# Node rows of a graph kernel's first two hops, loaded and stored four tiles at a time

## The chip, the cores and the metric

The kernel runs on one core of a Trainium2 chip. A core has five engines that work side by side and meet only at semaphores: TensorE (matmuls and transposes, PE in the profile), VectorE (DVE), ScalarE (ACT), GpSimd (POOL) and SyncE (SP). Here SP does nothing but issue DMAs, and POOL issues the gathers, whose row numbers come from a table. All DMAs are moved by 16 DMA engines; those that SP issues stand in one queue (q1 in the profile), those of POOL in another (q0). The metric is the device time of one execution in microseconds, lower is better.

## The reference

Two layers of a graph network on 50,000 nodes with 256 features and 25,000 edges (src to dst, with a weight each). The first is a residual of three convolutions with batch norms, and a layer norm. The second, in which the change lies, takes the result `x` through three hops over the edges and combines the four arrays with four weights:

```
def spmm(v):
    return jax.ops.segment_sum(edge_val[:, None] * v[edge_col], edge_row, num_segments=n)
...
for _ in range(CONV_ORDER):          # 3
    h = spmm(h)
    hops.append(h)
X = jnp.stack([x] + hops, axis=2)
return jnp.einsum('nik,iok->no', X, weight)
...
x = _layernorm(x + _L1_gnn_ref(x, src, dst, edge_weight, L1_gnn_weight), axis=-1)
```

With half as many edges as nodes, most nodes get nothing in any hop. Their row of the output is layernorm(x + x W0), with no gather.

## The kernel before

The rows of `x` after the first layer lie in DRAM as `z_rows` (`zrow`), 260 floats a row of which 256 are features. The second layer is `hop_pass(k)`, called for k = 1, 2, 3 one after the other, each a program of its own for the five engines with a barrier at its end. A pass walks over 196 tiles of 128 edges, sorted by destination. The loops over the tiles are written out in Python, so every engine has a fixed order of instructions:

- POOL gathers the 128 source rows of tile u into `xs` (seven buffers, L1778).
- VectorE makes the matrix `mw` that sums edges of one destination (L1993); TensorE multiplies it with the gathered rows into `ps` (L1934); ScalarE copies the sums to `h` (L1860); SP stores `h` into `hop1` or `hop2` (L1811), from which the next hop gathers.

TensorE would be idle for much of that, so passes 1 and 2 also carry one tile of 128 *nodes* with each tile of edges: together 392 node tiles, all rows of the output. This is the class `NodeTiles`. For node tile u

- `load`: SP brings the 128 rows into `zin` (L1677);
- `turn`: TensorE transposes them in two pieces into `pT` (L1692), and ScalarE copies that to `zT` (L1707);
- `product`: TensorE multiplies with W0 into `pz` (L1700), one tile later than `turn`;
- `add`: VectorE adds `zin` to it into `t` (L1622), takes mean and variance, and ScalarE and VectorE make the scale (`TileNorm`);
- `norm`: ScalarE writes the normed tile to `o` (L1656), four tiles later than `turn`;
- `store`: SP stores `o` to the output (L1681), seven tiles later.

All of these have four buffers (`RING`). Load u waits for the add of tile u-4, which read the buffer last; `norm` waits for the store of tile u-4. After the last tile SP waits for the hop's stores, fetches the first and last rows of all tiles (L1825) for sums that cross tile borders, and only then issues the last seven stores of the output.

Pass 3 has no node tiles. It uses `TileNorm` too, with the names `o_ln`.

Of the kernel before, what the change touches and what calls it, by code (L numbers as in the profile page):

```python
# [8 lines left out]
ACT = mybir.ActivationFunctionType  # L9
# [5 lines left out]
P = 128  # L15
# [26 lines left out]
def build_program(nc, d):  # L42

    with ExitStack() as ctx:
# [15 lines left out]
        def sems(name, n=RING):  # L60
            return [sem(f"{name}{k}") for k in range(n)]
# [79 lines left out]
        class Scatter:  # L141

            def __init__(self, name, dest, rows, values, index):
                self.dest, self.rows, self.values, self.index = dest, rows, values, index
                self.put = sem(f"{name}_put")
# [1460 lines left out]


        class TileNorm:
            def __init__(self, c2, name):
                def tmp(x, shape):  # L1610
                    return c2.enter_context(nc.sbuf_tensor(f"{name}_{x}", shape, F32))
                self.t, self.o = tmp("t", [P, RING, F]), tmp("o", [P, RING, F])
                self.st, self.mv = tmp("st", [P, RING, 6]), tmp("mv", [P, RING, 2])
                self.pad = tmp("pad", [P, 1])
                self.sd, self.rs, self.nm = tmp("sd", [P, RING]), tmp("rs", [P, RING]), tmp("nm", [P, RING])
                self.add_done, self.st_done, self.mv_done, self.sd_done, self.r_done, self.rs_done, self.ready = [
                    sem(f"{name}_{x}") for x in ("add", "stats", "mv", "sd", "r", "rs", "normed")]
# [35 lines left out]

            def normed(self, act, u, r):
                act.wait_ge(self.rs_done, u + 1)
                nc.scalar.activation(self.o[:, r, :], self.t[:, r, :], ACT.Identity, bias=self.nm[:, r:r + 1], scale=self.rs[:, r:r + 1]).then_inc(self.ready, 1)  # L1656

        class NodeTiles:  # L1660
            def __init__(self, c2, name, base):
                def tmp(x, shape):
                    return c2.enter_context(nc.sbuf_tensor(f"{name}_{x}", shape, F32))
                self.base = base
                self.zin, self.zT = tmp("zin", [P, RING, F]), tmp("zT", [P, RING, 2, P])
                self.ln = TileNorm(c2, name)
                self.pT = [c2.enter_context(nc.psum_tensor(f"{name}_pT{x}", [P, 2, P], F32)) for x in range(2)]
                self.pz = [c2.enter_context(nc.psum_tensor(f"{name}_pz{x}", [P, F], F32)) for x in range(2)]
                self.t_done, self.zt_ready, self.mm_done = [sem(f"{name}_{x}") for x in ("T", "zT", "mm")]
                self.z_in, self.stored = sems(f"{name}_in"), sems(f"{name}_st")  # L1670
                self.src = zrow[:, 0:F].rearrange("(u p) f -> u p f", p=P)
                self.dst = d["out"].rearrange("(u p) f -> u p f", p=P)

            def load(self, sp, u, r, at):
                if at != 0:
                    sp.wait_ge(self.ln.add_done, u - 3)
                sp.dma_start(self.zin[:, r, :], self.src[u + self.base]).then_inc(self.z_in[r], 16)  # L1677

            def store(self, sp, u, r):
                sp.wait_ge(self.ln.ready, u + 1)  # L1680
                sp.dma_start(self.dst[bass.ds(u + self.base, 1), :, :].rearrange("a p f -> (a p) f"), self.ln.o[:, r, :]).then_inc(self.stored[r], 16)  # L1681

            def all_stored(self, sp):
                for r in range(RING):
                    sp.wait_ge(self.stored[r], 16 * EI)

            def turn(self, pe, u, r, i, at):
                pe.wait_ge(self.z_in[r], 16 * i + 16)
                if not (at == 0 and r < 2):
                    pe.wait_ge(self.zt_ready, u - 1)  # L1690
                for c in range(2):
                    last = pe.transpose(self.pT[r % 2][:, c, :], self.zin[:, r, P * c:P * c + P], ident[:])  # L1692
                last.then_inc(self.t_done, 1)

            def product(self, pe, u, r, waits):
# [12 lines left out]

            def add(self, dve, u, r, waits):
                dve.wait_ge(self.mm_done, u + 1)  # L1710
                self.ln.add(dve, u, r, self.pz[r % 2][:], self.zin[:, r, :], waits)

            def norm(self, act, u, r, waits):
                if waits is not None:
                    act.wait_ge(self.stored[r], waits)
                self.ln.normed(act, u, r)


        def hop_pass(k):
# [6 lines left out]
            with ExitStack() as c2:  # L1726
                def tmp(name, shape, dt=F32):
                    return c2.enter_context(nc.sbuf_tensor(f"h{k}_{name}", shape, dt))
# [8 lines left out]
                if k == 1:  # L1737
                    far, slot_read = tmp("far", [P, ET]), s("slot")
                if k < 3:
                    nodes = NodeTiles(c2, f"n{k}", (k - 1) * ET)  # L1740
                else:
                    ins = tmp("ins", [P, RING, 2, F])
                    zi = tmp("zi", [P, RING, ZW])
                    z_in = sems("h3_zin")
                    xT = tmp("xT", [P, RING, 8, P])
                    zs, sT, st_, so = tmp("zs", [H2, 2, ZW]), tmp("sT", [P, 2, 8, H2]), tmp("st", [H2, 2, F]), tmp("so", [H2, 2, F])
                    sst, smv, ssd, srs = tmp("sst", [H2, 2, 6]), tmp("smv", [H2, 2, 2]), tmp("ssd", [H2, 2]), tmp("srs", [H2, 2])
                    ln = TileNorm(c2, "o_ln")
                    pT = [c2.enter_context(nc.psum_tensor(f"h3_pT{b}", [P, 4, P], F32)) for b in range(2)]
                    pz = [c2.enter_context(nc.psum_tensor(f"h3_pz{b}", [P, F], F32)) for b in range(2)]  # L1750
                    ta_done, tb_done, xa_ready, xb_ready, mm_done = s("Ta"), s("Tb"), s("xa"), s("xb"), s("mm")
                    in3, done3 = sems("h3_in"), sems("h3_out")
                    s_z, s_turn, s_turned, s_mm, s_var, s_sd, s_o = s("s_z"), s("s_turn"), s("s_turned"), s("s_mm"), s("s_var"), s("s_sd"), s("s_o")
                    hops = [x.rearrange("(u p) f -> u p f", p=P) for x in (hop1, hop2)]
                with nc.Block() as block:
# [51 lines left out]
                    def _(sp):  # L1807
                        if k < 3:
                            def store(u):
                                sp.wait_ge(h_ready, u + 1)  # L1810
                                sp.dma_start(dest[u], h[:, u % R7, :]).then_inc(stored[u % R7], 16)  # L1811

                            for u in range(ET):
                                nodes.load(sp, u, u % RING, u // RING)
                                if u >= 3:
                                    store(u - 3)
                                if u >= 7:
                                    nodes.store(sp, u - 7, (u - 7) % RING)
                            for u in range(ET - 3, ET):
                                store(u)  # L1820
                            for r in range(R7):
# [1 line left out]
                            by_tile = to.rearrange("(h q p) f -> p q h f", h=2, p=P)  # L1823
                            for p, t in ((0, fr), (P - 1, lr)):
                                sp.dma_start(t[:], by_tile[p]).then_inc(s_in, 16)  # L1825
                            for u in range(ET - 7, ET):
                                nodes.store(sp, u, u % RING)
                            nodes.all_stored(sp)
                        else:
                            def boundary(u):  # L1830
# [20 lines left out]
                    def _(act):  # L1851
# [21 lines left out]
                        for u in range(ET):  # L1873
                            if u >= 1:
                                evacuate(u - 1)
                            if k < 3:
                                nodes.turned(act, u, u % RING, u // RING)
                                if u >= 3:
                                    nodes.ln.deviation(act, u - 3, (u - 3) % RING)
                                if u >= 4:  # L1880
                                    nodes.norm(act, u - 4, u % RING, 16 * (u // RING - 1) if u >= 8 else None)
                            else:
                                if u >= 3:
                                    ln.deviation(act, u - 3, (u - 3) % RING)
                                if u >= 4:
                                    norm(u - 4)
                                if u >= 1:
                                    turned(u - 1)
                        evacuate(ET - 1)
                        if k < 3:  # L1890
                            for u in range(ET - 3, ET):
                                nodes.ln.deviation(act, u, u % RING)
                            for u in range(ET - 4, ET):
                                nodes.norm(act, u, u % RING, 16 * (n4 - 1))
                        if k == 3:
                            turned(ET - 1)
                            for u in range(ET - 3, ET):
# [7 lines left out]
                    def _(pe):  # L1905
# [22 lines left out]
                        for u in range(ET):  # L1928
# [4 lines left out]
                            pe.wait_ge(got[u % R7], 16 * (u // R7) + 16)  # L1933
                            pe.matmul(ps[r][:], mw[:, r, :], xs[:, u % R7, 0:F], start=True, stop=True).then_inc(ps_ready, 1)  # L1934
                            if k < 3:
                                nodes.turn(pe, u, r, u // RING, u // RING)
                                if u >= 1:
                                    nodes.product(pe, u - 1, (u - 1) % RING, u >= 3)
                            else:
# [235 lines left out]
```

## Time and profile before

| | us |
|---|---|
| median of 3 runs | 4698.55 (4698.47 to 4700.15) |
| the profiled execution | 4712.13 |
| its span, first to last instruction | 4710.2 |
| hop 1, about | 2925 to 3337 |
| hop 2, about | 3337 to 3710 |
| hop 3, about | 3710 to 4710 |

The profile is of one execution on the chip. For each instruction it has the start, the duration, and what ended the idle time of its engine ahead of it. A wait is put down to the releaser that came last. The duration of an SP row (SPq) is that of the issue; the transfer itself runs on the DMA engines behind it, and its share of busy time is a mean over all 16 of them. TensorE's granted clock is given as a share of its full speed.

Two earlier stages move rows of nodes in groups of four tiles already, and are looked at for comparison. One, at about 540 to 920 us, loads `g_xr` in DMAs of 556 KB (4,448 bytes on each of 128 partitions) and stores it again, beside gathers of single tiles into `g_xo`. The other, the dense stage at about 2340 to 2920 us, has two loads and a store of 512 to 556 KB for each group.

### The profile page before, as it was taken

What the parts mean: (1) busy time and instruction counts of PE and PEld (TensorE: products, weight loads), DVE (VectorE), ACT (ScalarE), POOL (GpSimd) and SP (SyncE); (2) the same over time, 40 slices, a digit from 0 to 9 for tenths busy, and PEclk for the clock granted to TensorE, in tenths of its full rate; (3) what the DMA queues carried; (4) which work ended last, traced back from release to release, by engine and by line L of the source; (5) the groups of instructions that cost most, each with busy time, mean ns of one, the idle gap of its engine ahead of it and who ended that gap; (6) DMA issues with size and microseconds to landing.
All of it is one profiled execution on the core that took longest, in us unless ns stands there. A gap on an engine that the chain in (4) does not pass through costs nothing. (4 is left out here: it accounts for less than half of the span.)

```text
span 4710.2 us, 77141 instructions
## 1 busy us (share of the span) xinstructions
PE 3725.2 (79%) x17758; PEld 2883.2 (61%) x17758; DVE 2390.7 (51%) x11049; ACT 1971.9 (42%) x5298; POOL 2398.7 (51%) x2373
## 2 busy tenths in 40 slices
PE   3777667758766766776599998888799799999998
PEld 2233456646645645555377776666577588888887
DVE  4888400035533344554477776666577434443343
ACT  0055344424423422222066665666577433333332
POOL 0775445766567747677200001545455366666664
PEclk9899899979979978787699999999899899999999
DMA  3035899869868865555188887999688433333332
GB/s 121 12 45 131 266 395 386 273 179 270 254 159 215 244 176 169 150 166 158 52 275 284 283 280 250 270 267 272 194 253 249 147 115 114 113 116 115 114 114 83
DMA packets 634369, 910.16 MB, mean 193 GB/s; under 512 B 117761, under 2 KB 508336, under 8 KB 634026
## 3 DMA queue, kind: packets, MB, share of 16 engines
q1 hardware_dynamic: 524266, 682.21, 45.9%
q0 software_dynamic: 107424, 223.06, 17.7%
q8 instruction: 121, 1.98, 0.2%
q14 instruction: 206, 1.69, 0.1%
q10 hardware_dynamic: 2352, 1.21, 0.1%
HBM read 602.81 MB, written 349.88 MB: 202 GB/s over the span
## 5 line engine op out<-in xcount | busy, mean ns | idle before, releaser
L1915 PE MATMUL h_pz<-l1w,h_xT 128*128 128x256 f32 x3136 | 723.8, 384 | 1.5 <-issue 1.5
L1215 PE MATMUL a_ps<-a_xs,a_mw 128*128 128x257 f32 x1176 | 448.7, 469 | 337.0 <-issue 150.4
L1915 PEld LDWEIGHTS h_pz<-l1w,h_xT 128*128 128x128 f32 x3136 | 580.0, 190 | 86.6 <-issue 1.9
L1778 POOL DMA_INDIRECT h_xs<-z_rows,other x196 | 195.7, 998 | 808.0 <-DVE h_xs L1985 630.0
L745 PEld LDWEIGHTS a_pg<-a_ty 128*128 128x128 f32 x2352 | 508.0, 217 | 102.0 <-ACT a_ty L922 3.8
L745 PE MATMUL a_pg<-a_ty 128*128 128x260 f32 (+1 forms) x2352 | 557.3, 364 | 3.0 <-ACT a_ty L922 3.0
L1778 POOL DMA_INDIRECT h_xs<-hop,idxh x392 | 397.1, 1013 | 218.0 <-PE h_ps L1934 138.3
L829 POOL DMA_INDIRECT a_xs<-l_rows,idx x392 | 404.2, 1031 | 153.5 <-issue 103.6
L1215 PEld LDWEIGHTS a_ps<-a_xs,a_mw 128*128 128x128 f32 x1176 | 205.5, 218 | 409.0 <-issue 191.2
L1491 PE MATMUL z_pz<-hmap,z_xT 128*128 128x256 f32 x1568 | 418.6, 390 | 23.8 <-ACT z_xT L1541 22.1
L1700 PE MATMUL n_pz<-l1w,n_zT 128*128 128x256 f32 x1568 | 406.6, 382 | 0.0
L1934 PE MATMUL h_ps<-h_xs,h_mw 128*128 128x256 f32 x1176 | 355.5, 384 | 54.4 <-DMA h_xs<-hop,idxh 41.1
L922 ACT ACTIVATE a_ty<-a_ty,dinv2rep 128x257 f32<-128x257 f32 x392 | 199.5, 509 | 463.0 <-DVE a_ty L967 248.0
L967 DVE TENSOR_TENSOR a_ty<-a_ps,a_xd 128x257 f32<-128x257 f32 x392 | 167.3, 427 | 438.0 <-PE a_ps L1215 403.7
L745 PE MATMUL g_p<-g_xr,g_xm 128*128 128x260 f32 (+1 forms) x1568 | 288.9, 338 | 114.7 <-ACT g_xm L699 114.7
L1866 ACT ACTIVATE h_xT<-h_pT 128x512 f32<-128x512 f32 x196 | 117.2, 598 | 600.2 <-PE h_pT L1925 600.2
L1622 DVE TENSOR_TENSOR o_ln_t<-h_pz,h_zi 128x256 f32<-128x256 f32 x196 | 83.3, 425 | 556.6 <-PE h_pz L1915 556.6
L745 PEld LDWEIGHTS g_p<-g_xr,g_xm 128*128 128x128 f32 x1568 | 246.7, 192 | 157.0 <-ACT g_xm L699 132.7
L1783 POOL DMA_INDIRECT h_zi<-z_rows,dstJ x196 | 196.6, 1003 | 237.7 <-DVE o_ln_t L1622 236.5
L1491 PEld LDWEIGHTS z_pz<-hmap,z_xT 128*128 128x128 f32 x1568 | 267.2, 190 | 63.6 <-ACT z_xT L1541 38.6
L922 ACT ACTIVATE a_ty<-a_ty,dinvrep 128x257 f32<-128x257 f32 x196 | 99.7, 509 | 439.6 <-DVE a_ty L967 435.9
L151 POOL DMA_INDIRECT node_table<-tabv,sidx x196 | 197.8, 1009 | 167.4 <-POOLq L58 104.5
(461 smaller groups left out, 7975.8 us busy)
## 6 DMA issues: line engine op xcount, KB each, us to landing
g_xr<-in_xw SPq DMA_DIRECT2D x98, 556.0 KB
l_rows<-g_xr SPq DMA_DIRECT2D x98, 556.0 KB
l_rows<-a_ty SPq DMA_DIRECT2D x392, 139.0 KB
z_hin<-l_rows SPq DMA_DIRECT2D x98, 556.0 KB
z_rows<-z_o SPq DMA_DIRECT2D x98, 520.0 KB
a_xd<-l_rows SPq DMA_DIRECT2D x392, 128.5 KB
z_xin<-in_x SPq DMA_DIRECT2D x98, 512.0 KB
n_zin<-z_rows SPq DMA_DIRECT2D x392, 128.0 KB
```

Of the source, the lines that this page charges most:

```text
L151: pool.indirect_dma_start(self.dest, bass.IndirectOffsetOnAxis(ap=self.index[:, u:u + 1], axis=0), self.values[:, u, :], None, bounds_chec ...
L745: last = pe.matmul(pg[k][:, P * k:XW], t[:, P * k:P * k + P], y[:, P * k:XW], start=False, stop=False)
L829: pool.indirect_dma_start(xs[:, r, :], None, table_of, bass.IndirectOffsetOnAxis(ap=idx[:, u:u + 1], axis=0), bounds_check=top, oob_is_err ...
L922: nc.scalar.activation(ty[:, r, 1, 0:W1], ty[:, r, 0, 0:W1], ACT.Copy, scale=scale[:, u:u + 1]).then_inc(yt_ready, 1)
L967: v.tensor_tensor(ty[:, r, 0, 0:W1], ps[u % NPS][:, 0:W1], xd[:, r, 0:W1], ALU.add).then_inc(t_ready, 1)
L1215: pe.matmul(ps[u % NPS][:, 0:W1], mw[:, u % RING, :], xs[:, r, 0:W1], start=True, stop=True).then_inc(ps_ready, 1)
L1491: pe.matmul(pz[n][:], xT[:, n, c, :], hmap[c][:], start=(c == 0), stop=False)
L1700: last = pe.matmul(self.pz[r % 2][:], self.zT[:, r, c, :], kept_w[0][:, c, :], start=(c == 0), stop=(c == 1))
L1778: pool.indirect_dma_start(xs[:, r, :], None, table_of, bass.IndirectOffsetOnAxis(ap=idx[:, u:u + 1], axis=0), bounds_check=top, oob_is_err ...
L1783: pool.indirect_dma_start(zi[:, u % RING, :], None, zrow, bass.IndirectOffsetOnAxis(ap=dstJ[:, u:u + 1], axis=0), bounds_check=node_top, o ...
L1915: last = pe.matmul(pz[u % 2][:], xT[:, r, c, :], kept_w[c // 2][:, c % 2, :], start=(c == 0), stop=(c == 7))
L1934: pe.matmul(ps[r][:], mw[:, r, :], xs[:, u % R7, 0:F], start=True, stop=True).then_inc(ps_ready, 1)
```

## The change

Loads and stores of node rows are taken together, four tiles in one DMA. The 512 rows of such a group are dealt out differently: partition p takes the four neighbouring rows 4p to 4p+3 of the group, and tile q of the group is the q-th of these rows on every partition. One piece of a load is then 4 x 260 floats (4,160 bytes, the padding columns come along) where it was 256 floats, and one piece of a store 4 x 256 floats. `zin` and `o` have three buffers of four tiles where they had four of one. Two loads go out ahead of the loop; load g waits for the adds of group g-3, and `norm` waits for the store of group g-3 at the first tile of a group only. The other arrays keep their four buffers. The hop stores are as before.

```
     class TileNorm:
-    def __init__(self, c2, name):
+    def __init__(self, c2, name, results=RING):
...
-        self.t, self.o = tmp("t", [P, RING, F]), tmp("o", [P, RING, F])
+        self.t, self.o = tmp("t", [P, RING, F]), tmp("o", [P, results, F])
...
-        nc.scalar.activation(self.o[:, r, :], self.t[:, r, :], ACT.Identity, ...
+        nc.scalar.activation(self.o[:, u % self.results, :], self.t[:, r, :], ACT.Identity, ...
...
     class NodeTiles:
-        self.zin, self.zT = tmp("zin", [P, RING, F]), tmp("zT", [P, RING, 2, P])
-        self.ln = TileNorm(c2, name)
+        self.zin, self.zT = tmp("zin", [P, 3, 4, ZW]), tmp("zT", [P, RING, 2, P])
+        self.ln = TileNorm(c2, name, 12)
...
-        self.src = zrow[:, 0:F].rearrange("(u p) f -> u p f", p=P)
-        self.dst = d["out"].rearrange("(u p) f -> u p f", p=P)
+        self.src = zrow.rearrange("(s p q) f -> s p (q f)", p=P, q=4)
+        self.dst = d["out"].rearrange("(s p q) f -> s p (q f)", p=P, q=4)
...
-    def load(self, sp, u, r, at):
-        if at != 0:
-            sp.wait_ge(self.ln.add_done, u - 3)
-        sp.dma_start(self.zin[:, r, :], self.src[u + self.base]).then_inc(self.z_in[r], 16)
+    def load(self, sp, g):
+        if g >= 3:
+            sp.wait_ge(self.ln.add_done, 4 * (g - 2))
+        sp.dma_start(self.zin[:, g % 3].rearrange("p q f -> p (q f)"), self.src[g + self.base]).then_inc(self.z_in[g % 3], 16)
...
+    def store(self, sp, g):
+        b = 4 * (g % 3)
+        sp.wait_ge(self.ln.ready, 4 * g + 4)
+        sp.dma_start(self.dst[g + self.base], self.ln.o[:, b:b + 4, :].rearrange("p q f -> p (q f)")).then_inc(self.stored[g % 3], 16)
...
     def turn
-        pe.wait_ge(self.z_in[r], 16 * i + 16)
+        if u % 4 == 0:
+            pe.wait_ge(self.z_in[u // 4 % 3], 16 * (u // 12) + 16)
...
     def norm
-        if waits is not None:
-            act.wait_ge(self.stored[r], waits)
+        if u >= 12 and u % 4 == 0:
+            act.wait_ge(self.stored[u // 4 % 3], 16 * (u // 12))
...
     SP's loop in hop_pass
+        for g in range(2):
+            nodes.load(sp, g)
         for u in range(ET):
-            nodes.load(sp, u, u % RING, u // RING)
             if u >= 3:
                 store(u - 3)
-            if u >= 7:
-                nodes.store(sp, u - 7, (u - 7) % RING)
+            if u % 4 == 3 and u // 4 + 2 < EI:
+                nodes.load(sp, u // 4 + 2)
+            if u % 4 == 2 and u >= 10:
+                nodes.store(sp, (u - 10) // 4)
...
-        for u in range(ET - 7, ET):
-            nodes.store(sp, u, u % RING)
+        for g in (EI - 2, EI - 1):
+            nodes.store(sp, g)
```

Two places of SP's order show what moves. The first is the start of a hop, before (the shapes are partitions x floats, x4 is four issues in a row):

```order
L1677 DMA n_zin<-z_rows 128x256 x4
L1811 DMA hop<-h_h 128x256
L1677 DMA n_zin<-z_rows 128x256
L1811 DMA hop<-h_h 128x256
L1677 DMA n_zin<-z_rows 128x256
```

And the same place in the change, up to the first store of the output:

```order
L1678 DMA n_zin<-z_rows 128x1040 x2
L1817 DMA hop<-h_h 128x256
L1678 DMA n_zin<-z_rows 128x1040
L1817 DMA hop<-h_h 128x256 x4
L1678 DMA n_zin<-z_rows 128x1040
L1817 DMA hop<-h_h 128x256 x3
L1683 DMA out_rows<-n_o 128x1024
```

Where four tiles were asked for ahead of the first hop store, eight are now; then each load stands behind four hop stores. The second place is the end of a hop, before:

```order
L1677 DMA n_zin<-z_rows 128x256
L1811 DMA hop<-h_h 128x256
L1681 DMA out_rows<-n_o 128x256
L1811 DMA hop<-h_h 128x256 x3
L1825 DMA h_fr<-hop 98x2x256
L1825 DMA h_lr<-hop 98x2x256
L1681 DMA out_rows<-n_o 128x256 x7
```

And in the change:

```order
L1678 DMA n_zin<-z_rows 128x1040
L1817 DMA hop<-h_h 128x256 x3
L1683 DMA out_rows<-n_o 128x1024
L1817 DMA hop<-h_h 128x256 x4
L1683 DMA out_rows<-n_o 128x1024
L1817 DMA hop<-h_h 128x256 x4
L1834 DMA h_fr<-hop 98x2x256
L1834 DMA h_lr<-hop 98x2x256
L1683 DMA out_rows<-n_o 128x1024 x2
```

A store of four tiles now stands ahead of the last four hop stores, and eight tiles instead of seven are stored after the edge rows.

## Rows read from the trace of the kernel before

**Rows 1.** Busy time by stretch: us, PE, PEld, DVE, ACT, POOL, PEclk, DMA share, GB/s

```profile
2945.00:3300.00 355.00, 305.03 (x1445) 227.81 (x1446) 241.76 (x1447) 244.97 (x723) 180.97 (x182) 0.99 0.94 269
3345.00:3690.00 345.00, 312.90 (x1543) 243.84 (x1543) 246.32 (x1346) 264.91 (x766) 190.73 (x192) 1.00 0.83 248
3760.00:4660.00 900.00, 900.00 (x4816) 782.71 (x4815) 361.46 (x1481) 306.89 (x740) 564.15 (x555) 1.00 0.38 115
```

**Rows 2.** Who waited for whom, 2945 to 3300: us in total, times, longest

```profile
POOL h_xs L1778 <- DVE tslot L1997: 136.9, 127, 2.3
PEld n_pT L1692 <- DMA n_zin<-z_rows: 103.8, 141, 2.9
...
DVE n_t L1622 <- PE n_pz L1700: 100.1, 137, 3.6
```

**Rows 3.** The same view, 3345 to 3690

```profile
PEld n_pT L1692 <- DMA n_zin<-z_rows: 73.2, 118, 2.3
```

**Rows 4.** Timeline: transposes at hop 1's end, gathers at its start (start, duration)

```profile
3308.69 0.38 PE L1692 MATMUL n_pT<-ident,n_zin 128*128 128x128 f32 x2
...
3310.21 0.38 PE L1692 MATMUL n_pT<-ident,n_zin 128*128 128x128 f32 x2
...
2934.85 1.00 POOL L1778 DMA_INDIRECT h_xs<-z_rows,other  x1 [0.30 <-issue]
...
2936.15 1.00 POOL L1778 DMA_INDIRECT h_xs<-z_rows,other  x1 [0.30 <-issue]
```

**Rows 5.** DMA view, 2945 to 3300: packets, MB, share; issues and their size

```profile
q1 hardware_dynamic: 77864, 70.91, 61.9%
q0 software_dynamic: 8729, 24.22, 31.7%
...
n_zin<-z_rows SPq DMA_DIRECT2D x181, 128.0 KB
```

**Rows 6.** The same view, 3345 to 3690

```profile
q1 hardware_dynamic: 82625, 75.25, 70.3%
q0 software_dynamic: 9220, 9.95, 12.3%
```

**Rows 7.** Timeline of hop 1: a load's issue, and the transposes that use it

```profile
3101.81 0.33 SPq L1677 DMA_DIRECT2D n_zin<-z_rows  x1
...
3106.11 0.44 PE L1692 MATMUL n_pT<-ident,n_zin 128*128 128x128 f32 x2 [0.37 <-DMA n_zin<-z_rows]
```

**Rows 8.** DMA view, 560 to 800, where g_xr is loaded and stored again

```profile
q1 hardware_dynamic: 32946, 80.12, 87.3%
q0 software_dynamic: 5472, 14.95, 15.7%
```

**Rows 9.** DMA view, 2380 to 2900, the dense stage

```profile
q1 hardware_dynamic: 39084, 147.10, 85.9%
```

**Rows 10.** Timeline: start of hop 1, first and last adds of both hops

```profile
2924.59 1.77 SPq L1677 DMA_DIRECT2D n_zin<-z_rows  x4
...
2926.89 1.11 POOL L1778 DMA_INDIRECT h_xs<-z_rows,other  x1 [630.01 <-DVE h_xs L1985]
...
2929.93 1.19 PE L1934 MATMUL h_ps<-h_xs,h_mw 128*128 128x256 f32 x2 [13.24 <-DMA h_xs<-z_rows,other]
...
2934.30 0.42 DVE L1622 TENSOR_TENSOR n_t<-n_pz,n_zin 128x256 f32<-128x256 f32 x1 [3.00 <-PE n_pz L1700]
...
3314.03 0.40 DVE L1622 TENSOR_TENSOR n_t<-n_pz,n_zin 128x256 f32<-128x256 f32 x1
...
3346.30 0.42 DVE L1622 TENSOR_TENSOR n_t<-n_pz,n_zin 128x256 f32<-128x256 f32 x1 [7.14 <-PE n_pz L1700]
...
3693.68 0.41 DVE L1622 TENSOR_TENSOR n_t<-n_pz,n_zin 128x256 f32<-128x256 f32 x1
```

**Rows 11.** Who waited for whom, 560 to 800

```profile
POOL g_xo L686 <- DMA own_rows<-g_xo: 105.2, 56, 2.9
```

More of the change, by code:

```diff
@@ L1608, in build_program @@
         class TileNorm:
-            def __init__(self, c2, name):
+            def __init__(self, c2, name, results=RING):
                 def tmp(x, shape):
                     return c2.enter_context(nc.sbuf_tensor(f"{name}_{x}", shape, F32))
-                self.t, self.o = tmp("t", [P, RING, F]), tmp("o", [P, RING, F])
+                self.results = results
+                self.t, self.o = tmp("t", [P, RING, F]), tmp("o", [P, results, F])
                 self.st, self.mv = tmp("st", [P, RING, 6]), tmp("mv", [P, RING, 2])
@@ L1655, in normed @@
                 act.wait_ge(self.rs_done, u + 1)
-                nc.scalar.activation(self.o[:, r, :], self.t[:, r, :], ACT.Identity, bias=self.nm[:, r:r + 1], scale=self.rs[:, r:r + 1]).then_inc(self.ready, 1)
+                nc.scalar.activation(self.o[:, u % self.results, :], self.t[:, r, :], ACT.Identity, bias=self.nm[:, r:r + 1], scale=self.rs[:, r:r + 1]).then_inc(self.ready, 1)
         class NodeTiles:
@@ L1669, in __init__ @@
                 self.t_done, self.zt_ready, self.mm_done = [sem(f"{name}_{x}") for x in ("T", "zT", "mm")]
-                self.z_in, self.stored = sems(f"{name}_in"), sems(f"{name}_st")
-                self.src = zrow[:, 0:F].rearrange("(u p) f -> u p f", p=P)
-                self.dst = d["out"].rearrange("(u p) f -> u p f", p=P)
-            def load(self, sp, u, r, at):
-                if at != 0:
-                    sp.wait_ge(self.ln.add_done, u - 3)
-                sp.dma_start(self.zin[:, r, :], self.src[u + self.base]).then_inc(self.z_in[r], 16)
@@ L1679, in store @@
-            def store(self, sp, u, r):
-                sp.wait_ge(self.ln.ready, u + 1)
-                sp.dma_start(self.dst[bass.ds(u + self.base, 1), :, :].rearrange("a p f -> (a p) f"), self.ln.o[:, r, :]).then_inc(self.stored[r], 16)
-            def all_stored(self, sp):
-                for r in range(RING):
-                    sp.wait_ge(self.stored[r], 16 * EI)
-            def turn(self, pe, u, r, i, at):
-                pe.wait_ge(self.z_in[r], 16 * i + 16)
-                if not (at == 0 and r < 2):
+                self.z_in, self.stored = sems(f"{name}_in", 3), sems(f"{name}_st", 3)
@@ L1690, in turn, with rows @@
+            def all_stored(self, sp):
+                for b in range(3):
+                    sp.wait_ge(self.stored[b], 16 * len(range(b, EI, 3)))
+            def rows(self, u):
+                return self.zin[:, u // 4 % 3, u % 4, 0:F]
+            def turn(self, pe, u, r):
+                if u % 4 == 0:
+                    pe.wait_ge(self.z_in[u // 4 % 3], 16 * (u // 12) + 16)
+                if u >= 2:
                     pe.wait_ge(self.zt_ready, u - 1)
                 for c in range(2):
-                    last = pe.transpose(self.pT[r % 2][:, c, :], self.zin[:, r, P * c:P * c + P], ident[:])
+                    last = pe.transpose(self.pT[r % 2][:, c, :], self.rows(u)[:, P * c:P * c + P], ident[:])
@@ L1710, in add, with norm @@
                 dve.wait_ge(self.mm_done, u + 1)
-                self.ln.add(dve, u, r, self.pz[r % 2][:], self.zin[:, r, :], waits)
-            def norm(self, act, u, r, waits):
-                if waits is not None:
-                    act.wait_ge(self.stored[r], waits)
+                self.ln.add(dve, u, r, self.pz[r % 2][:], self.rows(u), waits)
+            def norm(self, act, u, r):
+                if u >= 12 and u % 4 == 0:
+                    act.wait_ge(self.stored[u // 4 % 3], 16 * (u // 12))
                 self.ln.normed(act, u, r)
@@ L1739, in hop_pass @@
                 if k < 3:
-                    nodes = NodeTiles(c2, f"n{k}", (k - 1) * ET)
+                    nodes = NodeTiles(c2, f"n{k}", (k - 1) * EI)
                 else:
@@ L1880, in _ @@
                                 if u >= 4:
-                                    nodes.norm(act, u - 4, u % RING, 16 * (u // RING - 1) if u >= 8 else None)
+                                    nodes.norm(act, u - 4, u % RING)
                             else:
@@ L1893, in _ @@
                             for u in range(ET - 4, ET):
-                                nodes.norm(act, u, u % RING, 16 * (n4 - 1))
+                                nodes.norm(act, u, u % RING)
                         if k == 3:
@@ L1935, in _ @@
                             if k < 3:
-                                nodes.turn(pe, u, r, u // RING, u // RING)
+                                nodes.turn(pe, u, r)
                                 if u >= 1:
```

## The prediction

> **What bounds the kernel now.** I read the busy shares by stretch first, because only two stages are touched and an average over the span would hide them. The three hops are in [rows 1]. In the third, TensorE is busy for all of its 900 us and the DMA engines for 0.38 of it; nothing of it is changed, and I leave it alone. In the first two, no engine fills the time: TensorE is busy 305.03 of 355 us and 312.90 of 345 us, ScalarE and VectorE 69 to 77%. What stands out is the DMA share, 0.94 in hop 1 and 0.83 in hop 2. TensorE's granted clock is 0.99 and 1.00, the upper level (2.4 GHz), so the clock takes nothing here.
>
> Next, who waits. In both hops the first wait in the chain is for the load of node rows: the weight load of the two transposes waits 103.8 us for n_zin in hop 1 [rows 2] and 73.2 us in hop 2 [rows 3]; VectorE's n_t waits 100.1 us for the products that stand behind these transposes. POOL waits longest, but for a free slot: its gathers are ahead, not late.
>
> What would a tile cost without that wait? Hop 1 shows it in its last tiles, when all gathers are in and the queues are thin: the transposes of two tiles in a row start 1.52 us apart, neither waiting for a load [rows 4]. That is TensorE's own floor (2 transposes, 4 products, 2 gather sums). POOL's gathers follow each other at 1.30 us when nothing holds them [rows 4], so it does not raise the floor.
>
> Per tile now: hop 1 has 181 loads in 355 us, **1.961 us**; hop 2 has 192 gathers in 345 us, **1.797 us** [rows 1, 5]. Why is the load late? A load can be followed in [rows 7]: VectorE frees a buffer, SP issues at 3101.81, the transposes start at 3106.11, just released by it: 4.30 us from issue to use, more than two tile times, in a ring of four that holds the tile in use too.
>
> **The change, part by part.** The order on SP shows that each hop now has 49 loads of 520 KB and 49 stores of 512 KB in place of 196 and 196 of 128 KB; the hop stores (hop<-h_h) stay single. The other engines' instructions do not change, only their waits: TensorE waits for a load once in four tiles, ScalarE for a store once in four.
>
> *Cover of the load.* Load g is issued behind the hop store of tile 4g-8 and the add of tile 4g-9, and used at tile 4g, some six tiles later: at 1.6 to 1.8 us a tile that is 10 us, against 4.30 us now. Its wait on VectorE holds SP at about the point where the hop store ahead of it comes free anyway, so little is late behind it. Between load g and the store of group g-3 behind it stand three hop stores.
>
> *What the 16 engines have to move.* Work per tile is the queues' share times the stretch, over the tiles. Hop 1 [rows 5]: SP's queue 0.619 x 355/181 = 1.214 us, gathers 0.317 x 355/181 = 0.622 us, together 1.836. Those 1.214 us move 70.91/181 = 0.392 MB, so 1 KB pieces cost 3.10 us (of all 16 engines) per MB. Hop 2 [rows 6]: 0.703 x 345/192 = 1.263 us (3.22 us per MB) and gathers 0.221 us, 1.484 together.
>
> The price of pieces of 4 KB in this mix is not in these rows; two other stages bound it. The stage that streams node rows in 4,448-byte pieces with all engines full (240 us of it) pays 0.873 x 240/80.12 = 2.61 us per MB [rows 8], and that still has small pieces in it. The dense stage, which reads and writes pieces of 4,096 to 4,448 bytes, pays 0.859 x 520/147.10 = 3.04 over 520 us [rows 9]. One says 16% cheaper, the other 2%. Loads and stores of node rows are 0.133 + 0.131 = 0.264 MB a tile, the hop store 0.131 MB stays at its price. So:
>
> - hop 1 after: 0.131 x 3.10 + 0.264 x (2.61 to 3.04) + 0.622 = 1.72 to 1.83 us
> - hop 2 after: 0.131 x 3.22 + 0.264 x (2.61 to 3.04) + 0.221 = 1.33 to 1.45 us
>
> I take the lower price for both: hop 1 keeps its engines full, as that stage does; the dense stage leaves them idle for 14% [rows 9].
>
> A rule that speaks against: the Trainium skill, DMA: Bandwidth & Descriptors, Specifications, puts the smallest transfer for line rate at 512 B, so 1 KB pieces would be at line rate already; by it SP's price would not move, and hop 1 would need 1.84 us of the engines as now. The skill's Perfetto Trace Analysis, DMA Optimizations, says the contrary, that transfers under 2 KB carry much overhead. The two prices above lie between them.
>
> *How full the engines can get.* 0.94 now in hop 1; the two queues of [rows 8] add up to 1.03. In between I take 0.98: random gathers hold single engines up, and a load waits for the slowest of 16.
>
> *Hop 1:* 1.72/0.98 = 1.75 us a tile, DMA-bound still, above TensorE's 1.52. Not all 196 tiles gain: the adds run from 2934.30 to 3314.03 [rows 10], 379.7 us for 195 steps, 1.947 each, since the first and last few go at TensorE's pace already. About 182 gain 0.21: **38 us**. Bounds: 1.83/0.94 = 1.95 gives 2 us; 1.72/1.03 = 1.67 gives 53; TensorE's floor 80.
>
> *Hop 2:* work 1.33 is 0.88 of TensorE's 1.52, so TensorE becomes the bound; with some load still late now and then I take 1.55. The adds run from 3346.30 to 3693.68 [rows 10], 1.781 a step; 195 x 0.23 = **45 us**. Bounds: 1.65, where half of the wait stays, gives 26; the floor 51.
>
> *Start of a hop.* TensorE starts 5.3 us after the first load's issue, released by the first gather, not by a load [rows 10]. Two loads of 520 KB ahead of that gather are 1.06 x 2.61 = 2.8 us of the engines. Most of it lies in the 2.3 us between the issue and the gather; I put 1 us a hop, **-2 us**, with 0 and 3 as bounds. At a hop's end the last four n_o no longer wait for stores of the ring before, but the sums of the edge rows end later than they do, so nothing is won.
>
> *Sum:* 38 + 45 - 2 = 81 us off the profiled execution's 4712.13 us. That one is 13.58 us above the median of the runs, and I take the same 81 us off the median: 4698.55 - 81 = **4618 us**.
>
> **The rivals.**
>
> *A. Bigger pieces give nothing, only cover.* Hop 1 still needs 1.84 us; at 0.98 full that is 1.87, 182 x 0.09 = 16 us. Hop 2 needs 1.48, so TensorE's 1.52 leaves no slack, say 1.60: 35 us. With -2, 4698.55 - 49 = **4650**. For it: the dense stage's 3.04 [rows 9].
>
> *B. TensorE bounds both hops.* If the gathers wait less among fewer, longer pieces (0.62 us for their 0.13 MB in hop 1 is far above SP's price), both hops run at 1.53: 182 x 0.43 + 195 x 0.25 - 2 = 125 us, **4574**. For it: two queues at 1.03 [rows 8]; against it: the same gathers' rows are random and stay so.
>
> *C. The load is late as before.* A load of four tiles frees its first tile only with its last byte. If it takes over 10 us to land, nothing is gained: **4698**. Against it: 520 KB are 1.4 us of the engines, even behind a store of the same size and gathers.
>
> *D. Slower: hop stores land late behind the bursts.* ScalarE's h_h (L1860) waits for the hop store seven tiles back, all on SP's one queue, now behind up to 1 MB at once. ScalarE then runs seven tiles per landing: at 13.2 us it is as slow as both hops are now (1.88 on average), at 14 us 2.0 a tile, 196 x (0.04 + 0.20) = 47 us more, **4746**. For it: beside transfers of 556 KB POOL waited 105.2 us for single-tile stores to land [rows 11]. Against it: a load and a store together are 2.8 us of the engines, doubled by gathers between them 5.6.
>
> A page's rule bears on D: in the Trainium skill, DMA: Bandwidth & Descriptors, Queues, rings and completion order, each engine takes turns between queues packet by packet; by that a gather passes a burst, a hop store on the same queue does not. No row here shows the turns.
>
> **Chances.** Forecast 0.46, A 0.24, B 0.16, C 0.07, D 0.07. A change under 0.2% (9 us) is about what measurements of this kernel cannot tell from none. Faster is all but C and D: 0.86; the same 0.07; slower 0.07. The range leaves C and D out and takes in A and B with some slack: 4570 to 4668; the forecast's own is 4595 to 4640.
>
> **What would show it.** Right: transposes wait for n_zin under 20 us in hop 2 and tiles stand 1.55 us apart; in hop 1 the DMA share rises to 0.97 or more, tiles at 1.75, SP's price per MB falls below 2.9. A shows an unchanged price, B a hop 1 at TensorE's floor, C the old wait on n_zin once in four tiles, D waits of h_h on hop stores. I am wrong above all if the price of 4 KB loads is not that of the stage I took, or if the gathers change with their neighbours.

## The result and the profile after

The change ran in **4568.27 us** (median of 4 runs, 4565.77 to 4571.06) beside 4699.35 us for the kernel before (4 runs, 4698.47 to 4708.82): a ratio of **0.9717**, 95% interval 0.97 to 0.9734, some 131 us less. It is faster, by 50 us more than forecast, and lies 1.7 us below the low end of the range (4570); the nearest rival is B with 4574.

Busy time by stretch of the changed kernel, for the three hops (columns as in [rows 1]):

```profile
2940.00:3220.00 280.00, 280.00 (x1480) 242.39 (x1479) 247.51 (x1480) 260.27 (x740) 180.35 (x181) 1.00 1.01 348
3265.00:3520.00 255.00, 255.00 (x1349) 220.77 (x1347) 215.33 (x1179) 240.85 (x674) 169.12 (x171) 1.00 0.92 296
3600.00:4500.00 900.00, 899.73 (x4812) 782.11 (x4811) 361.64 (x1482) 306.77 (x741) 561.80 (x553) 1.00 0.39 114
```

TensorE is now busy all of the time in hops 1 and 2, as it was and is in hop 3. The DMA engines move 348 GB/s in hop 1, with a share of 1.01 (two queues' packets overlap, so it can pass 1); before, the share was 0.94 at 269 GB/s [rows 1].

The waits of hop 1, 2940 to 3220, longest first:

```profile
POOL h_xs L1784 <- issue: 88.0, 173, 0.6
ACT n_o L1657 <- DVE n_nm L1649: 4.7, 31, 0.2
POOL h_xs L1784 <- DVE tslot L2006: 4.0, 4, 3.1
POOL h_xs L1784 <- PE h_ps L1943: 1.2, 4, 0.3
DVE n_t L1623 <- PE n_pz L1706: 0.3, 2, 0.2
```

The 103.8 us for n_zin [rows 2] are gone altogether, and of VectorE's 100.1 us behind them 0.3 are left. In hop 2 no wait on n_zin is left either.

The first load's issue, and the first and the last add of each of the two hops, from the timeline (start, duration):

```profile
2917.76 0.82 SPq L1678 DMA_DIRECT2D n_zin<-z_rows  x2
...
2927.84 0.42 DVE L1623 TENSOR_TENSOR n_t<-n_pz,n_zin 128x256 f32<-128x256 f32 x1 [3.32 <-PE n_pz L1706]
...
3224.01 0.40 DVE L1623 TENSOR_TENSOR n_t<-n_pz,n_zin 128x256 f32<-128x256 f32 x1
...
3256.96 0.42 DVE L1623 TENSOR_TENSOR n_t<-n_pz,n_zin 128x256 f32<-128x256 f32 x1 [7.87 <-PE n_pz L1706]
...
3552.14 0.40 DVE L1623 TENSOR_TENSOR n_t<-n_pz,n_zin 128x256 f32<-128x256 f32 x1
```

Hop 1 takes 296.2 us for 195 steps, 1.519 each; hop 2 takes 295.2, 1.514 each. That is 83.6 and 52.2 us less than in [rows 10], 135.8 of the 140.9 us by which the two profiled spans differ (4710.2 and 4569.3). The rest lies outside: by its first load's issue the changed kernel is 6.8 us ahead (2917.76 against 2924.59), where nothing was changed, and at the start of hop 1, between the hops and behind them it loses 1.7. The profiled execution before took 12.8 us more than its median (4712.13 and 4699.35), so some of these gains may be that execution's own.

The transposes of three tiles in the middle of hop 1 stand 1.51 to 1.52 us apart with no wait, the floor of [rows 4]:

```profile
3100.44 0.38 PE L1698 MATMUL n_pT<-ident,n_zin 128*128 128x128 f32 x2
...
3101.95 0.38 PE L1698 MATMUL n_pT<-ident,n_zin 128*128 128x128 f32 x2
...
3103.47 0.38 PE L1698 MATMUL n_pT<-ident,n_zin 128*128 128x128 f32 x2
```

The DMA view of hop 1, 2945 to 3200 (packets, MB, share of 16 engines; then issues):

```profile
q1 hardware_dynamic: 36387, 66.66, 71.0%
q0 software_dynamic: 8094, 22.47, 30.0%
...
n_zin<-z_rows SPq DMA_DIRECT2D x42, 520.0 KB
hop<-h_h SPq DMA_DIRECT2D x169, 128.0 KB
h_xs<-z_rows,other POOLq DMA_INDIRECT x169
```

Per tile (168 tiles of 1.516 us in 255 us) SP's queue takes 0.710 x 255/168 = 1.08 us of the engines, against the forecast's 0.131 x 3.10 + 0.264 x 2.61 = 1.10. The gathers take 0.300 x 255/168 = **0.455 us where the same gathers took 0.622** [rows 5].

### The profile page after: what moved, and what is told of

The parts are those of the page before. It is cut to its first block and busy times, and to the rows that moved or that the text cites. A ratio compares the mean times of both kernels' runs of the same rounds, so it can differ in the third digit from the quotient of the medians.

```text
span 4569.3 us, 75967 instructions
## 1 busy us (share of the span) xinstructions
PE 3670.6 (80%) x17758; PEld 2901.2 (63%) x17758; DVE 2389.9 (52%) x11049; ACT 1989.8 (44%) x5298; POOL 2402.5 (53%) x2373
## 5 line engine op out<-in xcount | busy, mean ns | idle before, releaser
L151 POOL DMA_INDIRECT node_table<-tabv,sidx x196 | 198.7, 1014 | 167.7 <-POOLq L58 103.8
```

The lines of the kernel that those rows point to most:

```text
L151: pool.indirect_dma_start(self.dest, bass.IndirectOffsetOnAxis(ap=self.index[:, u:u + 1], axis=0), self.values[:, u, :], None, bounds_chec ...
```

## The experiments

Two theories stood against each other. One is *work*: before, hop 1 was held by what its DMAs cost the 16 engines, and larger pieces made that cheaper. The other is *cover* (how long ahead of its use a load is issued): hop 1 was held by the time from a buffer's release to the landed load, in a ring of four buffers, and the packets' busy time is partly waiting that shrinks when more is queued. In the table a step is the time from a hop's first add to its last, over 195.

| run | us | ratio to before (95%) | step, hop 1 | hop 2 |
|---|---|---|---|---|
| before | 4699.35 | 1 | 1.947 | 1.781 |
| the change | 4568.27 | 0.9717 (0.97 to 0.9734) | 1.519 | 1.514 |
| e1_eight_buffers | 4590.32 | 0.9784 (0.9767 to 0.9801) | 1.574 | 1.576 |
| e2_groups_small_pieces | 4558.20 | 0.9721 (0.9701 to 0.974) | 1.517 | 1.513 |
| e3_two_groups | 4667.85 | 0.9934 (0.9913 to 0.9954) | 1.849 | 1.687 |
| e4_loads_by_four | 4644.52 | 0.9903 (0.9885 to 0.9922) | 1.768 | 1.723 |
| e5_stores_by_four | 4691.49 | 0.9997 (0.9985 to 1.0008) | 1.950 | 1.802 |
| e6_half_products | 4493.37 | 0.9582 (0.9555 to 0.9609) | 1.357 | 1.311 |
| e7_before_half_products | 4652.47 | 0.9921 (0.9896 to 0.9946) | 1.844 | 1.649 |
| e8_half_products_small_pieces | 4503.07 | 0.9595 (0.9571 to 0.9619) | 1.420 | 1.307 |
| e9_gather_in_order | 4706.29, one run | | 1.943 | not read |
| e10_twelve_buffers | 4581.31 | 0.9779 (0.9763 to 0.9795) | 1.573 | 1.566 |
| e11_hop_stored_twice | 4790.96 | 1.0215 (1.0193 to 1.0236) | 2.132 | 2.114 |
| e12_loads_by_four_twelve_results | 4563.91 | 0.9721 (0.9705 to 0.9737) | 1.517 | 1.513 |
| e13_single_loads_stores_by_four | 4566.94 | 0.9724 (0.9708 to 0.974) | 1.513 | 1.513 |

Ratios are taken against runs of the kernel before on the same chip, so they and not the microseconds are to be compared.

**e1: only cover, single tiles.** The kernel before with eight buffers for `zin` and `o`, and load u+4 issued where load u was:

```diff
-   self.zin ... tmp("zin", [P, RING, F])
+   self.zin ... tmp("zin", [P, 8, F])          # o too
...
-   nodes.load(sp, u, u % RING, u // RING)
+   if u + 4 < ET:
+       nodes.load(sp, u + 4)
```

> The kernel before with eight single-tile buffers for zin and o in place of four, and each load issued four tiles earlier; pieces stay 1 KB, 196 loads and stores a hop. If cover alone made the gain (theory 1), both hops run at TensorE's 1.52 us a tile and the time is 4565 to 4580 us, the gathers' packets get as cheap as in the change. If piece size is needed too (theory 2), hop 1 stays on the DMA engines at its 1.84 us of work, 1.82 to 1.88 us a tile with a share near 1.0, hop 2 near 1.55 to 1.60, and the time is 4635 to 4655 us.

Hop 1, busy time by stretch, then its waits:

```profile
2945.00:3200.00 255.00, 248.72 (x1291) 209.20 (x1289) 216.06 (x1291) 221.68 (x646) 161.62 (x162) 1.00 1.03 332
```

```profile
PEld n_pT L1693 <- DMA n_zin<-z_rows: 15.0, 26, 1.3
```

Buffers alone, with the same 128 KB DMAs in 1 KB pieces, give 0.0216 of the change's 0.0283: three quarters, less than was expected of cover alone. A step is still 1.57 us, and in these 255 us 26 loads come late. The engines move 332 GB/s where they moved 269, so 269 was not what they could do.

**e2: the change with the old pieces.** A group of four tiles in one DMA, its rows dealt out as before, so that pieces are 1 KB:

```diff
-   self.src = zrow.rearrange("(s p q) f -> s p (q f)", p=P, q=4)
+   self.src = zrow[:, 0:F].rearrange("(s q p) f -> s p q f", p=P, q=4)    # dst likewise
```

> The change with its groups, buffers and order, but each row a piece of its own (a group is four tiles of 128 neighbouring rows, 512 pieces of 1 KB in one DMA). Theory 1 (cover and fewer DMAs): like the change, 4565 to 4580 us. Theory 2 (piece size): hop 1 at 1.80 to 1.88 us a tile on full DMA engines, hop 2 at 1.55, 4630 to 4655 us.

The two queues of hop 1, 2945 to 3200:

```profile
q1 hardware_dynamic: 68646, 66.17, 76.7%
q0 software_dynamic: 8072, 22.39, 27.4%
```

The time is that of the change. Nearly twice the packets cost SP's queue 0.767 x 255/66.17 = 2.96 us of the engines per MB instead of 2.72 (0.710 x 255/66.66), and nothing in the kernel's time. And the work of the engines per tile, in the pieces of the kernel before, is now (0.767 + 0.274) x 255/168 = 1.58 us, not 1.836. The Trainium skill (DMA: Bandwidth & Descriptors, Specifications), whose 512 B for line rate the prediction set aside, stood nearer to this than the 2 KB of its Perfetto Trace Analysis, DMA Optimizations.

**e3: the change with less cover.** Two groups of buffers for the loads, so that a load goes out some two tiles ahead of its use:

```diff
-   self.zin ... tmp("zin", [P, 3, 4, ZW])
+   self.zin ... tmp("zin", [P, 2, 4, ZW])
...
-   if u % 4 == 3 and u // 4 + 2 < EI:
-       nodes.load(sp, u // 4 + 2)
+   if u % 4 == 3 and 2 <= u // 4 + 1 < EI:
+       nodes.load(sp, u // 4 + 1)
```

> The change with two group buffers for the loads in place of three, each load issued some two tiles (3 us) before its first use. If cover is what made the gain, a load of 520 KB needs 4 to 6 us to land and each of 2 x 49 groups waits 1 to 3 us: 4660 to 4860 us. If the larger pieces made it, the time stays within 30 us of the change's 4568.

The waits of 2945 to 3250:

```profile
PEld n_pT L1698 <- DMA n_zin<-z_rows: 61.6, 37, 3.9
```

Once in four tiles the load is late, as rival C has it. All of the change but its cover for loads gives 0.0066 of the 0.0283.

**e4 and e5: one half of the change each.** e4 takes the loads by four and stores single tiles from four buffers; e5 the reverse:

```diff
 e4
-   def store(self, sp, g):
...
+   def store(self, sp, u):
+       sp.wait_ge(self.ln.ready, u + 1)
+       sp.dma_start(self.dst[u // 4 + self.base][:, u % 4, :], self.ln.o[:, u % RING, :]).then_inc(self.stored[u % RING], 16)
 e5
-   def load(self, sp, g):
...
+   def load(self, sp, u):
+       if u >= RING:
...
+       sp.dma_start(self.zin[:, u % RING, :], self.src[u // 4 + self.base][:, u % 4, :]).then_inc(self.z_in[u % RING], 16)
```

> The change for loads alone: stores are single tiles of 1 KB pieces with four buffers of o. Theory 1: 4565 to 4580 us, since the loads' cover is all there. Theory 2: 0.131 MB a tile go back to 3.10 us per MB, hop 1 needs about 1.53 + 0.10 = 1.63 us or more, 196 x 0.11 = 22 us lost in hop 1, 4585 to 4610 us.

> The change for stores alone: loads are single tiles of 1 KB pieces with four buffers and no more cover than before. Theory 1: the transposes wait for n_zin as before and nearly nothing is gained, 4680 to 4700 us. Theory 2: the stores' cheaper pieces thin the queue for loads and gathers, hop 1 falls to 1.80 us and hop 2 to 1.70, 4645 to 4670 us.

Waits of e4, 2945 to 3250:

```profile
ACT n_o L1657 <- DMA out_rows<-n_o: 87.1, 47, 3.0
DVE n_t L1623 <- ACT n_o L1657: 46.7, 41, 2.0
PEld n_pz L1705 <- ACT n_zT L1712: 44.9, 41, 2.0
```

Waits of e5, 2945 to 3290:

```profile
PEld n_pT L1697 <- DMA n_zin<-z_rows: 86.9, 89, 2.8
```

e5 gives nothing: the late load remains. e4 was a miss for what was expected of it. With the loads early, a second limit comes up that the trace of before hid: `norm` waits 87.1 us for a store four tiles back, ScalarE's copies to `zT` stand behind it, and TensorE waits for these. The ring of `o` was as short as that of `zin`.

**e12 and e13: the two limits taken away one way each.** e12 is e4 with twelve buffers for `o`, stores still single; e13 is e5 with twelve buffers for `zin`, loads still single and ten tiles ahead:

```diff
 e12
-   self.ln = TileNorm(c2, name)
+   self.ln = TileNorm(c2, name, 12)
 e13
-   self.zin ... tmp("zin", [P, RING, F])
+   self.zin ... tmp("zin", [P, 12, F])
```

> The kernel of e4 (loads by four, stores single) with twelve buffers of o in place of four, nothing else. If the store of the tile four back is what held e4 at 1.77 us a tile (n_o waiting 87 us for it), this kernel comes to TensorE's 1.52 in both hops, 4560 to 4580 us, with 2.25 issues of 0.5 us a tile on SP. If single stores in 1 KB pieces load the engines too much, it stays above 4600.

> The kernel of e5 (stores by four, loads single in 1 KB pieces) with twelve buffers of zin and loads ten tiles ahead. If e10's last 0.05 us a tile came from SP, which issues three DMAs of 0.5 us a tile there, this one with 2.25 issues has no such wait and both hops run at 1.52, 4560 to 4575 us. If it came from loads in single 1 KB tiles, it stays at 1.57 with h_h waiting for hop stores, 4580 to 4590 us.

Both reach the change. The longest wait of ScalarE in e12, 2945 to 3200, is no longer for a store:

```profile
ACT n_o L1657 <- DVE n_nm L1649: 15.1, 97, 0.4
```

So either half may stay single, if its ring is long and the other half goes by four.

**e10: both single, twelve buffers.** e1 with rings of twelve and loads ten tiles ahead.

> The kernel of e1 with twelve single-tile buffers for zin and o and loads issued ten tiles ahead. Cover theory: the 22 late loads a hop of e1 are gone, both hops at 1.52 us a tile, 4560 to 4575 us as the change. If single-tile DMAs of 1 KB pieces are a limit of their own (SP's issues, or the engines), it stays at e1's 4590.

No load is late any more, yet a step is still 1.57 us. Waits of 2945 to 3200:

```profile
ACT h_h L1864 <- DMA hop<-h_h: 24.8, 40, 2.1
```

And SP's issues (start, duration of the issue):

```profile
3095.72 0.46 SPq L1812 DMA_DIRECT2D hop<-h_h  x1
3096.22 0.49 SPq L1682 DMA_DIRECT2D out_rows<-n_o  x1
3096.75 0.46 SPq L1678 DMA_DIRECT2D n_zin<-z_rows  x1
3097.26 0.45 SPq L1812 DMA_DIRECT2D hop<-h_h  x1
3097.75 0.52 SPq L1682 DMA_DIRECT2D out_rows<-n_o  x1
3098.31 0.44 SPq L1678 DMA_DIRECT2D n_zin<-z_rows  x1
3098.80 0.47 SPq L1812 DMA_DIRECT2D hop<-h_h  x1
```

Six issues back to back take 3098.80 - 3095.72 = 3.08 us, 1.54 a tile, above TensorE's 1.516. The change has 1.5 issues a tile (a hop store, a quarter of a load, a quarter of a store), e12 and e13 have 2.25, e10 three. That fewer DMAs bring the last 26 to 29 us (0.9779 less 0.9717 to 0.9724, of 4699) is shown by e12 and e13. That it is SP's own time, and not the number of DMAs behind it, is read from these rows and not tried apart; and the rows are from a busy stretch. Over 2945 to 3200 SP itself waits 47.2 us for other engines:

```profile
SPq L1682 <- ACT n_o L1657: 17.2, 47, 0.7
SPq L1678 <- DVE n_t L1623: 15.8, 45, 1.4
SPq L1812 <- ACT h_h L1864: 14.2, 47, 1.3
```

So SP's issues are the bound in places, and what holds the rest of e10 stays open.

**e6, e7, e8: what the DMAs can do when TensorE wants less.** Half of the node tiles' matrix work is left out, from the change (e6), from the kernel before (e7) and from e2 (e8):

```diff
-   for c in range(2):
+   for c in range(1):        # turn and product; zT likewise
```

> The change with half of each node tile's matrix work left out: one transpose, half of the copy zT and one of two products, so TensorE needs about 0.98 us a tile, VectorE about 1.34, POOL 1.30; DMAs as in the change. If the DMA share of 1.01 in hop 1 is work that can't shrink, hop 1 stays at 1.50 us a tile and hop 2 falls to its 0.92 x 1.51 = 1.39: 2 + 23 us, 4540 to 4550 us. If a packet's time holds waiting that shrinks when asked, both hops fall to VectorE's and ScalarE's pace, 1.35 to 1.40: 4500 to 4520 us.

> The kernel before with the same half left out. If the ring of four and the load's 4.3 us set its pace, hops 1 and 2 move little: from issue to use of a load nothing changes, only the tile's own way from transposes to add gets some 0.5 us shorter in a round of four tiles, so 1.80 to 1.95 and 1.65 to 1.78 us a tile, 4650 to 4690 us. If TensorE's time were on the path in full, 0.5 us a tile would go, 4500 to 4550.

> The kernel of groups in 1 KB pieces with the same half left out. If pieces of 4 KB are really cheaper for the engines, this one is DMA-bound earlier than e6: hop 1 at 1.51 to 1.58 us a tile, hop 2 near 1.46, 4540 to 4560 us and 15 us or more behind e6. If they are not, it equals e6 within 0.2%.

Hop 1 of e6, of e7 and of e8, busy time by stretch:

```profile
2945.00:3150.00 205.00, 169.74 (x766) 119.23 (x765) 190.86 (x1215) 185.00 (x608) 152.38 (x154) 1.00 1.04 393
```

```profile
2945.00:3250.00 305.00, 206.74 (x821) 135.41 (x820) 216.13 (x1315) 201.85 (x657) 163.39 (x165) 0.94 0.96 284
```

```profile
2945.00:3150.00 205.00, 165.08 (x727) 118.35 (x727) 182.76 (x1163) 177.25 (x581) 145.71 (x147) 0.98 1.07 377
```

e7's wait, 2945 to 3250:

```profile
PEld n_pT L1692 <- DMA n_zin<-z_rows: 154.5, 145, 3.2
```

e7 is the plainest of all: with TensorE busy for only 206.74/165 = 1.25 us a tile (at a granted clock of 0.94), a tile of the kernel before still takes 1.844 us at 284 GB/s, and 145 loads are waited for while 165 tiles go by. Its ring of four was the bound. e6 says that a share of 1.01 at 348 GB/s is no bound either: at 1.04 the same engines move 393 GB/s. Only here may pieces count. The queues of hop 1, 2945 to 3150, in e6 and in e8:

```profile
q1 hardware_dynamic: 32723, 59.88, 76.6%
q0 software_dynamic: 7341, 20.37, 26.8%
```

```profile
q1 hardware_dynamic: 59594, 57.45, 80.7%
q0 software_dynamic: 7035, 19.51, 25.9%
```

SP's queue pays 0.766 x 205/59.88 = 2.62 us per MB with 4 KB pieces and 0.807 x 205/57.45 = 2.88 with 1 KB, and hop 1 is 0.06 us a step apart, some 12 us, in one profiled execution of each. Hop 2 is equal, and the intervals of the two totals overlap, so a gain in time from larger pieces is not shown here either.

**e9: gathers in order.** Hop 1's gathers take sorted rows. The rows that hop 2 takes differ with that, so only hop 1 is read, in one execution:

```diff
-   idx, weight = (other, wK) if k == 1 else (idxh, w23)
+   idx, weight = (dstJ, wK) if k == 1 else (idxh, w23)
```

> The kernel before with hop 1's gathers reading rows by the sorted destinations in place of the random sources, so the values and hop 2's lists differ; only hop 1 is read. If the gathers' long packets come from random rows, they fall from 0.61 to about 0.32 to 0.40 us a tile; if then hop 1's pace falls by as much (to 1.70), the DMA engines' work bounded it, and if it stays within 0.10 of 1.95, the load's way did. If the packets stay near 300 ns, randomness was not their cause.

```profile
q1 hardware_dynamic: 63969, 58.25, 63.0%
q0 software_dynamic: 7113, 19.74, 30.4%
```

In 2960 to 3250 a packet of the gathers' queue is busy for 0.304 x 16 x 290/7113 = 198 ns on the mean, against 0.317 x 16 x 355/8729 = 206 ns before [rows 5] (the expectation's "near 300" is too high for both). A step stays at 1.943 us. That rows are random is not what makes gathers dear here.

**e11: more work.** The kernel before with every hop store made twice, the second to an array that nobody reads:

```diff
+   for x in (dest, spare.rearrange("(u p) f -> u p f", p=P)):
+       sp.dma_start(x[u], h[:, u % R7, :]).then_inc(stored[u % R7], 16)
```

> The kernel before with every hop store made a second time into a spare array: 0.131 MB in 1 KB pieces more a tile for the DMA engines of hops 1 and 2, nothing less. If the DMA share of before is work (1.836 and 1.484 us a tile, theory of the prediction), the second store adds 0.41 us to each and hop 1, full already, goes to 2.3 us a tile or more, hop 2 to 1.9 to 2.0: 4790 to 4830 us. If a good part of it is waiting that shrinks as the queues fill (about 1.50 us of real work in hop 1), the pace rises only by what the load has to stand behind: hop 1 at 2.0 to 2.1, hop 2 at 1.8 to 1.9, 4705 to 4745 us, and the gathers' packets get shorter though more is moved.

This one does not separate the theories. The total, 103 us above its own runs of before, lies within what work predicts (some 90 to 130 more), but hop 1, at 2.13, is below it and hop 2, at 2.11, above. The extra store also stands ahead of the next load in SP's order, so it takes cover away as well as adding work. Still, hop 1 moves 306 GB/s there, more than the 269 that were held to be nearly all it could.

## Why the prediction was wrong

**Who waits, and the floor.** Right: the load was late, and 1.52 us is what both hops run at without it.

**Cover of the load.** Right: no wait on n_zin is left, and e3, with less lead, brings it back. The prediction stopped at the 4.30 us from issue to use; the rest of the round gives the pace. One tile after these transposes comes the product, then the add that frees the buffer, then the next load into it:

```profile
3109.19 0.42 DVE L1622 TENSOR_TENSOR n_t<-n_pz,n_zin 128x256 f32<-128x256 f32 x1 [0.36 <-PE n_pz L1700]
...
3109.64 0.33 SPq L1677 DMA_DIRECT2D n_zin<-z_rows  x1
```

From issue (3101.81, [rows 7]) to issue this round of a buffer takes 7.83 us, and with four buffers that is 7.83/4 = 1.96 us a tile, hop 1's pace before. The DMA engines enter it only through the 4.30 us. Another part was missing. The prediction wrote "ScalarE for a store once in four" and gave it no price; e4 shows that without the longer ring of `o` the change's gain would be a third (0.0097 of 0.0283).

**What the 16 engines have to move: here it failed.** The step "Work per tile is the queues' share times the stretch, over the tiles", 1.836 us in hop 1, took busy time for work that stays when the flow rises, and from it came "1.72/0.98 = 1.75 us a tile, DMA-bound still". The product is no fixed cost. With the same bytes in the same pieces it is 1.836 before, 1.03 x 255/162 = 1.62 in e1, where the DMAs are the same too, 1.58 in e2 and 1.07 x 205/147 = 1.49 in e8: a part of it must be waiting, for what is left open. In the sum, the term that was mis-sized is the gathers', kept at 0.622 and measured at 0.455; SP's, forecast at 1.10, was 1.08. Together they are 1.53, and 1.53/1.01 = 1.52 is no more than TensorE's floor. The choice of 0.98 for the share was off as well: in [rows 5] a packet of the gathers does keep an engine longer than one of SP's (206 ns against 0.619 x 16 x 355/77864 = 45), but beside the same gathers the shares came to 1.01 to 1.07. Hop 1 gave 83.6 us instead of 38, 46 us more, nearly all of the 50 missed. Two of the signs set for being right in hop 1, a share of 0.97 or more and a price below 2.9 per MB, came true all the same; they could not tell the two theories apart. The Trainium skill (Perfetto Trace Analysis, Identifying the Most-Contended Engine) advises against occupancy as the measure for the DMA engines, since there are 16 of them, and for HBM utilization; the traces agree that the share misleads, 0.94 at 269 GB/s before and 1.04 at 393 in e6.

**Price of a piece.** With 2.61 for the larger pieces the forecast for SP's queue is 1.10/0.395 = 2.77 us per MB, near the 2.72 measured. But the price carried a gain that it does not bring: e2 reaches the same time without it. So the 38 us were argued from a cause that e2 takes away at no loss.

**Hop 2.** Mechanism right, TensorE became the bound; 1.55 was set for loads still late now and then, none was, and 1.514 gave 52 us instead of 45.

**Start of a hop.** From the first load's issue at 2917.76 to the first add at 2927.84 are 10.08 us in hop 1, against 9.71 before [rows 10]: 0.4 us, not 1.

**The rivals.** B came true in its number, and gathers do take less. But they do not need the "fewer, longer pieces" of its condition: in e2, with 1 KB pieces, they take 0.274 x 255/168 = 0.42 us a tile. What was said against it, that the rows are random, e9 shows to weigh little. A is right about the pieces and wrong about hop 1 for the reason above. C and D did not come; D's wait is seen in small in e10, where the hop stores share SP with twice the DMAs of the change.

**How much each part brings.** Cover for loads and stores 0.022 of the 0.028 (e1, e10), fewer DMAs the rest (e12, e13), by SP's issues as far as e10's rows show; pieces nothing (e2). No version that does all of the work beats the change: e2, e12 and e13 lie within its interval, since all stand at TensorE's floor.

## What to carry to other kernels

In this kernel a DMA share near 1 said that something was always under way, not that the engines could do no more. Before calling a stage DMA-bound, lengthen its ring and see whether GB/s rise, or take work off the engine that is fed and see whether the step follows. Read a ring as a loop: the time of a whole round, from a load's issue over its use and the buffer's release to the next issue, divided by the number of buffers, is the least time of a step (here 7.83/4). Each ring on the path, the stores' as well, has to be long enough. When the rings are long, count the issues per step on the queue that issues them.

## What the runs showed of the hardware that was not expected

- The gathers' queue kept its packets busy for less time the faster all data flowed in hop 1: 206 ns a packet on the mean at 269 GB/s (before), 198 at 270 (e9), 0.242 x 16 x 340/7542 = 175 at 306 (e11), 0.300 x 16 x 255/8094 = 151 at 351 (the change), 0.268 x 16 x 205/7341 = 120 at 393 (e6). What they wait for is left open; the order of the rows accounts for little of it.

  e11's row of that queue, 2960 to 3300:

```profile
q0 software_dynamic: 7542, 20.93, 24.2%
```

- Back to back, one SP issue of a 128 KB DMA took 0.44 to 0.52 us with 0.04 to 0.05 between the issues (e10's rows); three of them are 1.54 us, a little more than TensorE's step.
- 1 KB pieces were as good as 4 KB ones in time at 349 GB/s (e2). In hop 1 of e6 and e8, at 393 and 377 GB/s, steps of 1.357 and 1.420 us stand apart, not clear of noise in the totals.
